# Three pairs of the third layer moved behind the next chunk's second layer, in a recommendation model's interaction kernel

## The chip, the cores and the metric

The kernel runs on one core of a Trainium2 chip. The metric is the device time of one execution in microseconds (us). Five engines of the core work side by side and meet at semaphores: TensorE (PE in the rows, PEld its weight loads), VectorE (DVE), ScalarE (ACT), GpSimd (POOL), and SyncE (SP), which here only starts DMA transfers.

## What is computed

For each of 2048 examples, 39 embedding rows of 16 numbers are gathered from 39 tables. Three interaction layers follow, and then three small dense layers. Cut to what matters:

```
def _L0_rec_ref(inputs, w0, w1, w2, b0, b1, b2):
    B, F0, D = (256, 39, 16)
    x0 = inputs
    xk = inputs
    params = [(w0, b0), (w1, b1), (w2, b2)]
    n_layers = len(params)
    direct = []
    for idx, (W, b) in enumerate(params):
        z = jnp.einsum('bhd,bkd,hks->bsd', x0, xk, W) + b[None, :, None]
        z = jax.nn.relu(z)
        if idx != n_layers - 1:
            half = z.shape[1] // 2
            xk = z[:, :half, :]
            direct.append(z[:, half:, :])
        else:
            direct.append(z)
    logit = jnp.sum(jnp.concatenate(direct, axis=1), axis=-1)
    return logit
e = jnp.stack([tbl_0[ids[:, 0]], ..., tbl_38[ids[:, 38]]], axis=1)
z = _L0_rec_ref(e, L0_rec_w0, L0_rec_w1, L0_rec_w2, L0_rec_b0, L0_rec_b1, L0_rec_b2)
h = jnp.concatenate([z, dense_ctx], axis=1)
h = jnp.maximum(h @ W_top1 + b_top1, 0.0)
h = jnp.maximum(h @ W_top2 + b_top2, 0.0)
y = h @ W_top3
```

Layer idx needs the first half of the outputs of layer idx-1 for the same examples, so the three layers of one piece of the batch can't run side by side.

## The kernel before

**Tiling.** The batch goes in 16 blocks of 128 examples, and a block in 4 chunks (k = 0 to 3). A chunk is 4 of the 16 embedding positions for 128 examples, 512 columns. A pass over one chunk is called a step; there are 64. The loop over the blocks runs as a hardware loop, with the first and the last block written out.

**Pairs.** The sum over h and k of a layer is cut into tiles of up to 128 products (rows) of 512 columns, and two tiles make a pair, the unit of work. Layers 1 and 2 have 10 pairs each, layer 0 has 4 (the last of them one tile). For each pair VectorE multiplies a piece of x0 by xk (`multiply`), and TensorE multiplies the products by the weights into the layer's sum, in the PSUM tile `acc` (`accumulate`, the matmuls of line 756). There are three kinds of pair:

- F: VectorE writes plain float32 (`zF`), and TensorE multiplies with float32 weights, four weight loads a pair.
- D: VectorE writes to PSUM (`zD`), ScalarE rounds a copy (`hiD`, line 544), VectorE subtracts it to get the rest (`loD`, line 693), and TensorE makes six matmuls: `hiD` with `wL` and `wH` for both tiles, `loD` with `wH` for both.
- P: VectorE writes to SBUF (`zP`), ScalarE rounds (`hiP`, line 539), and GpSimd subtracts (`loP`, line 432). The six matmuls are those of D.

The buffers are rings: `RF, RPZ, RPH, RPL, RDH, RDL = 2, 3, 3, 2, 2, 2` for `zF`, `zP`, `hiP`, `loP`, `hiD`, `loD`; `zD` is one.

**Between the layers.** When TensorE has made the last matmul of a layer, ScalarE reads `acc` (`maps`): twice 64 rows into the next layer's `xk1` or `xk2` (line 556), and the other half into `sum01` or `dir01` (line 561); of layer 2 it takes all rows (line 566). `acc` has two banks, which the layers take in turn. VectorE can't begin a layer before its `xk` is written.

**Order.** Each step works layer 1 of its chunk, then layer 0 of the next chunk, then layer 2 of its own: `LAYERS = (1, 0, 2)`. The order within them stands in tables written by hand: `VECTOR` (VectorE's multiplies, with `l` for `loD`), `TENSOR` (TensorE's, `h3` for the rounded part of pair 3 or a whole F pair, `l3` for its rest), `SCALAR_AT` and `POOL_AT` (beside which pair other tasks stand) and `SLOTS` (how many gathers GpSimd issues behind each of its `loP`). In a step there are 8 F, 7 D and 9 P pairs. Each engine works its own list strictly in order.

**Loads.** The embedding block, transposed, is written by SyncE to a scratch array in HBM (line 337, `x0_scratch`, five copies) and read back in the layouts that VectorE needs: `rep` (line 316; ScalarE copies it to the PSUM tile `repP`, line 570) and `rot` (line 318) for layer 0, `bcA` (line 324, two buffers) for the first four pairs of layers 1 and 2, and `bcB` (line 330, one buffer in three groups) for the other six. SyncE's list in a step is: `bcA` of the next chunk, then `rep` and `rot` two chunks ahead, then the three groups of `bcB` of the next chunk, each once the third layer has read the group. In step k = 2 the next block comes in between: GpSimd's gathers (line 422) must have landed, ScalarE reorders them (line 576), TensorE transposes them in two halves (line 769), ScalarE copies each half (line 583), and SyncE writes it to the scratch array.

The small dense layers (lines 789 to 804) of a block are done in the next block's steps 1 and 3.

Of the kernel before, what the change touches and what calls it, by code (L numbers as in the profile page):

```python
# [11 lines left out]
P = 128  # L12
FIELDS = 39
D = 16
# [16 lines left out]

VECTOR = {1: "FDPFlPDFlPDFl", 0: "PFPF", 2: "DPFlDPlDPPlDFl"}

TENSOR = {
    1: "h0 h1 h2 l1 h3 l2 h4 h5 l5 h6 l4 h7 h9 h8 l8 l7",  # L40
    0: "h1 h0 l0 h3 h2 l2",
    2: "h2 h1 h0 l1 l0 h3 l3 h4 l4 h6 h5 h7 l5 h8 l6 h9 l8 l7",
}
HALF_AFTER = [1, 4]
TOP3_AFTER = 8

SCALAR_AT = {
    "maps2": (1, 4), "rep": (1, 6), "maps1": (0, 1), "top1": (0, 2), "top2": (0, 2), "embD": (2, 0),
    "dense": (2, 2), "half0": (2, 3), "half1": (2, 5), "top3": (2, 7), "maps0": (2, 8),
}  # L50
POOL_AT = {
    "finish2": (1, 3), "add2": (0, 0), "add01": (0, 2),
}
RF, RPZ, RPH, RPL, RDH, RDL = 2, 3, 3, 2, 2, 2
# [4 lines left out]

# [7 lines left out]
]  # L67
LATE_SLOTS, EARLY_FROM = 21, 23
EARLY = sum(SLOTS[EARLY_FROM:])

LAYERS = (1, 0, 2)
PAIRS = {layer: [(kind, VECTOR[layer].replace("l", "")[:p].count(kind))
                 for p, kind in enumerate(VECTOR[layer].replace("l", ""))] for layer in LAYERS}
ORDER = {layer: [(x[0], int(x[1:])) for x in TENSOR[layer].split()] for layer in LAYERS}
BEFORE = {kind: {layer: sum(VECTOR[x].count(kind) for x in LAYERS[:LAYERS.index(layer)]) for layer in LAYERS}
          for kind in "FDP"}
PER_STEP = {kind: sum(VECTOR[x].count(kind) for x in LAYERS) for kind in "FDP"}
AHEAD = {kind: VECTOR[0].count(kind) for kind in "FDP"}


def tiles_of(layer, pos):

    return 1 if layer == 0 and pos == 3 else 2


def build(nc, ins, y_out):
# [3 lines left out]
    with ExitStack() as ctx:  # L90
# [21 lines left out]
        n_f = sum(tiles_of(layer, p) for layer in LAYERS for p, (kind, _) in enumerate(PAIRS[layer]) if kind == "F")  # L112
# [72 lines left out]
        s_out = sem("s_acc_read")  # L185
# [13 lines left out]
        class Step:  # L199
# [5 lines left out]
            def n(self, kind, layer, i):  # L205

                cut = AHEAD[kind] if self.tail and layer == 2 else 0
                return AHEAD[kind] + PER_STEP[kind] * self.k + BEFORE[kind][layer] + i - cut

# [3 lines left out]
            def stage(self, layer):  # L213

                return 1 + 3 * self.k + {1: 0, 0: 1, 2: 2}[layer] - (1 if self.tail and layer == 2 else 0)

            def steps(self):

                return self.b * STEPS + self.k

        class Ahead(Step):
# [5 lines left out]
            def n(self, kind, layer, i):  # L227
                return i

            def stage(self, layer):  # L230
                return 0

            def steps(self):
                return -1

# [6 lines left out]
        def multiplied(st, layer, pos):  # L242

            kind, i = PAIRS[layer][pos]
            return {"F": s_mulF, "D": s_mulD, "P": s_mulP}[kind], st.count(kind, st.n(kind, layer, i) + 1)
# [168 lines left out]
        def _(pool):  # L414
# [34 lines left out]
            for i in range(AHEAD["P"]):  # L449
                low(Ahead(), 0, i)  # L450
# [446 lines left out]
```

## Time and profile before

| | us |
|---|---|
| median of 3 runs | 2703.98 (2703.33 to 2707.79) |
| the profiled execution, own time | 2710.85 |
| its span, first to last instruction | 2709.0 |
| TensorE matmul busy | 2468.3 (91%) |
| VectorE busy | 2270.5 (84%) |
| GpSimd busy | 2142.0 (79%) |
| ScalarE busy | 1457.0 (54%) |
| DMA queue of SyncE, share of the 16 DMA engines' time | 53.4% |

In rows of busy time by stretch, each engine's microseconds stand with its count of instructions in brackets. Busy shares are means over the whole span, start and end included. Three engines are over three quarters busy, so no single share names the limit. For that one looks at single steps, at which engine waits there, and for whom. A weight load (PEld) is issued beside the matmul before it, so the distance from one load to the next is what a matmul takes on TensorE.

### The profile page before, as it was taken

What the parts mean: (1) busy time and instruction counts of PE and PEld (TensorE: products, weight loads), DVE (VectorE), ACT (ScalarE), POOL (GpSimd) and SP (SyncE); (2) the same over time, 40 slices, a digit from 0 to 9 for tenths busy, and PEclk for the clock granted to TensorE, in tenths of its full rate; (3) what the DMA queues carried; (4) which work ended last, traced back from release to release, by engine and by line L of the source; (5) the groups of instructions that cost most, each with busy time, mean ns of one, the idle gap of its engine ahead of it and who ended that gap; (6) DMA issues with size and microseconds to landing.
All of it is one profiled execution on the core that took longest, in us unless ns stands there. A gap on an engine that the chain in (4) does not pass through costs nothing.

```text
span 2709.0 us, 32846 instructions
## 1 busy us (share of the span) xinstructions
PE 2468.3 (91%) x8912; PEld 1636.4 (60%) x8912; DVE 2270.5 (84%) x2001; ACT 1457.0 (54%) x1737; POOL 2142.0 (79%) x1379
## 2 busy tenths in 40 slices
PE   0799989999998999999999999999989999999998
PEld 0465656656565666656656566666656656566665
DVE  0688879989888988889889788988889989888995
ACT  1455545655555555555645555555555645555553
POOL 5687878878787887878878787877878878788754
PEclk9999999999999999999999899999999999999998
DMA  3837646465555647555465555547456466555541
GB/s 101 277 114 240 200 159 214 137 235 198 196 187 189 203 149 242 179 191 201 144 236 190 188 195 191 203 147 241 161 191 218 126 231 213 169 199 188 206 159 47
DMA packets 277373, 504.63 MB, mean 186 GB/s; under 512 B 24688, under 2 KB 35408, under 8 KB 277088
## 3 DMA queue, kind: packets, MB, share of 16 engines
q1 hardware_dynamic: 256960, 499.02, 53.4%
q0 software_dynamic: 20384, 5.26, 1.9%
q8 instruction: 13, 0.21, 0.0%
q14 instruction: 16, 0.13, 0.0%
HBM read 478.64 MB, written 25.57 MB: 186 GB/s over the span
## 4 chain that ended last, share of the span: by engine, by line
PE 44%; issue 23%; POOL 23%; DMA 6%; DVE 2%; SPq 1%; ACT 1%; POOLq 0%; DVEq 0%; ACTq 0%
PE acc L756 40%; POOL loP L432 12%; POOL emb L422 9%; DMA bcB<-x_scratch 3%; DMA x_scratch<-x0T 2%; PE misc L789 1%; POOL sum L485 1%; PE misc L790 1%; DVE loD L693 1%; POOL sum L489 1%; DVE zP L681 0%; SPq L337 0%; DVE zD L685 0%; PE misc L769 0%; SPq L316 0%
## 5 line engine op out<-in xcount | busy, mean ns | idle before, releaser
L432 POOL TENSOR_TENSOR loP<-zP,hiP 128x1024 fp32r<-128x1024 f32 (+1 forms) x576 | 1377.1, 2396 | 386.6 <-ACT hiP L539 371.8
L756 PE MATMUL acc<-zF,wF 128*128 128x512 f32 (+2 forms) x1920 | 935.4, 607 | 23.6 <-DVE zF L678 23.6
L539 ACT ACTIVATE hiP<-zP 128x1024 fp32r<-128x1024 f32 (+1 forms) x576 | 602.7, 1057 | 538.5 <-DVE zP L681 526.9
L422 POOL DMA_INDIRECT emb<-in_tbl,ids_sb x637 | 608.8, 956 | 149.4 <-issue 122.4
L544 ACT ACTIVATE hiD<-zD 128x1024 fp32r<-128x1024 f32 x448 | 460.2, 1027 | 416.3 <-DVE zD L685 288.3
L756 PE MATMUL acc<-hiP,wL 128*128 128x512 f32 (+1 forms) x1152 | 540.3, 469 | 44.3 <-ACT hiP L539 44.3
L693 DVE TENSOR_TENSOR loD<-zD,hiD 128x1024 fp32r<-128x1024 f32 x448 | 547.0, 1221 | 16.9 <-ACT hiD L544 16.7
L756 PEld LDWEIGHTS acc<-zF,wF 128*128 128x128 f32 (+2 forms) x1920 | 367.7, 194 | 293.4 <-issue 246.5
L756 PE MATMUL acc<-loP,wH 128*128 128x512 f32 (+1 forms) x1152 | 430.8, 455 | 70.1 <-POOL loP L432 67.5
L756 PE MATMUL acc<-hiP,wH 128*128 128x512 f32 (+1 forms) x1152 | 458.6, 398 | 0.0
L681 DVE TENSOR_TENSOR zP<-bcB,xk 128x1024 f32<-128x1024 f32 x320 | 382.6, 1212 | 64.1 <-DMA bcB<-x_scratch 63.8
L756 PE MATMUL acc<-hiD,wL 128*128 128x512 f32 x896 | 412.4, 460 | 0.2 <-ACT hiD L544 0.2
L756 PE MATMUL acc<-hiD,wH 128*128 128x512 f32 x896 | 357.6, 399 | 0.0
L756 PE MATMUL acc<-loD,wH 128*128 128x512 f32 x896 | 311.2, 429 | 38.8 <-DVE loD L693 38.8
L756 PEld LDWEIGHTS acc<-loP,wH 128*128 128x128 f32 (+1 forms) x1152 | 211.3, 191 | 214.9 <-POOL loP L432 120.2
L685 DVE TENSOR_TENSOR zD<-bcA,xk 128x1024 f32<-128x1024 f32 x192 | 235.6, 1227 | 125.6 <-ACT xk L556 123.4
L685 DVE TENSOR_TENSOR zD<-bcB,xk 128x1024 f32<-128x1024 f32 x256 | 313.8, 1226 | 4.4
L756 PEld LDWEIGHTS acc<-hiP,wL 128*128 128x128 f32 (+1 forms) x1152 | 220.8, 192 | 142.1 <-ACT hiP L539 56.3
L678 DVE TENSOR_TENSOR zF<-bcA,xk 128x1024 f32<-128x1024 f32 x192 | 233.7, 1217 | 74.8 <-PE acc L756 50.5
L678 DVE TENSOR_TENSOR zF<-bcB,xk 128x1024 f32<-128x1024 f32 x192 | 232.8, 1212 | 53.2 <-DMA bcB<-x_scratch 53.1
L756 PEld LDWEIGHTS acc<-hiP,wH 128*128 128x128 f32 (+1 forms) x1152 | 220.9, 192 | 88.2 <-issue 46.6
L556 ACT ACTIVATE xk<-acc,columns 64x512 f32<-64x512 f32 x256 | 166.5, 650 | 170.2 <-PE acc L756 165.3
(47 smaller groups left out, 1627.1 us busy)
## 6 DMA issues: line engine op xcount, KB each, us to landing
bcB<-x_scratch SPq DMA_DIRECT2D x192, 1024.0 KB, 5.5
bcA<-x_scratch SPq DMA_DIRECT2D x128, 1024.0 KB, 9.4
rot<-x_scratch SPq DMA_DIRECT2D x64, 1792.0 KB, 7.6
x_scratch<-x0T SPq DMA_DIRECT2D x64, 390.0 KB
rep<-x_scratch SPq DMA_DIRECT2D x192, 78.0 KB
emb<-in_tbl,ids_sb POOLq DMA_INDIRECT x637
bcA<-in_w_rows SPq DMA_DIRECT2D x2, 1280.0 KB, 9.3
wt<-in_W_top SPq DMA_DIRECT2D x2, 512.0 KB, 11.0
```

The source lines that it names most:

```text
L422: pool.indirect_dma_start(emb[:, field, :], None, ins[f"tbl_{field}"][:, :], bass.IndirectOffsetOnAxis(ap=ids_sb[:, field:field + 1], axis ...
L432: nc.gpsimd.tensor_tensor(loP[:rows, n % RPL, :, :], zP[:rows, n % RPZ, :, :], hiP[:rows, n % RPH, :, :].bitcast(F32), ALU.subtract).then_ ...
L485: nc.gpsimd.tensor_tensor(sum2[:, :], sum2[:, :], dir2[:, :], ALU.add).then_inc(s_add2, 1)
L489: nc.gpsimd.tensor_tensor(sum01[:, :], sum01[:, :], dir01[:, :], ALU.add).then_inc(s_add01, 1)
L539: nc.scalar.activation(hiP[:rows, n % RPH, :, :], zP[:rows, n % RPZ, :, :], ACT.Copy).then_inc(s_hiP, 1)
L544: nc.scalar.activation(hiD[:rows, n % RDH, :, :], zD[:rows, :, :], ACT.Copy).then_inc(s_hiD, 1)
L556: nc.scalar.activation(xk[h * HALF:(h + 1) * HALF, :], src[0:HALF, :], ACT.Relu, bias=bias[0:HALF, layer:layer + 1]).then_inc(ready, 1)
L678: nc.vector.tensor_tensor(zF[:rows, n % RF, 0:tiles, :], x0, xk, ALU.mult).then_inc(s_mulF, 1)
L681: nc.vector.tensor_tensor(zP[:rows, n % RPZ, 0:tiles, :], x0, xk, ALU.mult).then_inc(s_mulP, 1)
L685: nc.vector.tensor_tensor(zD[:rows, 0:tiles, :], x0, xk, ALU.mult).then_inc(s_mulD, 1)
L693: nc.vector.tensor_tensor(loD[:rows, n % RDL, :, :], zD[:rows, :, :], hiD[:rows, n % RDH, :, :].bitcast(F32), ALU.subtract).then_inc(s_loD, 1)
L756: mm = nc.tensor.matmul(acc[:, stage_n % 2, :], w, x, start=begin and t == 0, stop=end and t == len(terms) - 1)
```

## The change

A step is now cut into four segments, worked in the order `"0", "H", "1", "T"`: layer 0 of the next chunk, the first seven pairs of layer 2 of this chunk (H, the head), layer 1 of the next chunk, and the last three pairs of layer 2 of this chunk (T, the tail). Before the loop, layers 0 and 1 of the first chunk are worked; the last step has H and T alone.

- One P pair of a step becomes an F pair: 9 F, 7 D and 8 P.
- `acc` has three banks, one for each layer. For it, `repP` is given up: `rep` is copied into the PSUM tile of `xk1`, once the last multiply of layer 1 has read that.
- `zP` and `hiP` are rings of four.
- Layer 2 takes its pairs in another order (`ORDER2`: first the six of `bcB`, then the four of `bcA`). `bcB` of the next chunk is loaded during H, first in SyncE's step; `rep`, `rot` and `bcA` are loaded two chunks ahead. In step k = 2 both halves of the next block are written to the scratch array in one place, ahead of `rep` and `rot`.
- `maps` of layer 1 waits until the last multiply of T has read `xk2`.
- The tables of tasks and gathers are new throughout.

```diff
-VECTOR = {1: "FDPFlPDFlPDFl", 0: "PFPF", 2: "DPFlDPlDPPlDFl"}
+SEGMENTS = ("0", "H", "1", "T")
+VECTOR = {
+    "0": "PFPF",
+    "H": "DPlDPlFDFl",
+    "1": "DFPlPDFlFDPFl",
+    "T": "FDPl",
 }
...
+TENSOR = (
+    "top2 dense 0h1 top1 0h0 0h2 Hh1 0h3 Hh0 Hh2 0l0 Hl0 Hl2 half0 0l2 Hh3 top3 Hh4 Hh5 Hh6 Hl5 "
+    "half1 Hl1 1h1 1h0 1h2 Hl3 1h3 1l0 1h5 1l2 1h6 1h4 1l3 1h7 1l4 1h8 1h9 1l8 1l7 Th0 Th1 Th2 Tl1 "
+    "Tl2"
+).split()
...
-RF, RPZ, RPH, RPL, RDH, RDL = 2, 3, 3, 2, 2, 2
+RF, RPZ, RPH, RPL, RDH, RDL = 2, 4, 4, 2, 2, 2
...
+ORDER2 = [4, 5, 6, 7, 8, 9, 0, 1, 2, 3]
...
-        acc = ps("acc", [P, 2, CHUNK])
-        xk1 = ps("xk1", [P, CHUNK])
+        acc = ps("acc", [P, 3, CHUNK])
+        xk1 = ps("rep_or_xk1", [P, CHUNK])
         xk2 = ps("xk2", [P, CHUNK])
-        repP = ps("repP", [P, CHUNK])
...
                     if not is_tail(b, k):
-
-                        s, v = multiplied(st, 2, DOUBLE - 1)
-                        used, written = in_registers(sp, v - PER_STEP[PAIRS[2][DOUBLE - 1][0]], 32 * nb + 32)
-                        wait_count(sp, s, used)
-                        sp.wait_ge(s_x0w[nk // 2], written)
-                        load_bcA(nb, nk)
+                        for q in range(GROUPS_B):
+                            s, v = multiplied2(st, DOUBLE + 2 * q + 1)
+                            used, written = in_registers(sp, v, 32 * nb + 32)
+                            sp.wait_ge(s, used)
+                            if q == 0 and nk % 2 == 0:
+                                sp.wait_ge(s_x0w[nk // 2], written)
+                            load_bcB(nb, nk, q)
...
                         sp.wait_ge(s_gather, gathered(b + 1))
                         load_ids(b + 2)
-                        sp.wait_ge(s_trout, 3 * b + 4)
-                        write_x0(b + 1, 0)
+                        for g in range(HALVES):
+                            sp.wait_ge(s_trout, 3 * b + 4 + g)
+                            write_x0(b + 1, g)
...
                         load_rot(rb, rk)
-                    if not is_tail(b, k):
-                        for q in range(GROUPS_B):
-                            sp.wait_ge(*multiplied(st, 2, DOUBLE + 2 * q + 1))
-                            load_bcB(nb, nk, q)
-                            if q == 0 and k == 2 and not last(b):
-                                sp.wait_ge(s_trout, 3 * b + 5)
-                                write_x0(b + 1, 1)
+                        sp.wait_ge(*multiplied2(st, DOUBLE - 1))
+                        load_bcA(rb, rk)
...
+                    if layer == 1 and st.steps() >= 0:
+                        act.wait_ge(*multiplied(st, "T", len(PAIRS["T"]) - 1))
                     for h in range(2):
...
-            def rep_to_psum(c):
+            def rep_to_psum(c, st=None):
+                if st is not None:
+                    act.wait_ge(*multiplied(st, "1", len(PAIRS["1"]) - 1))
                 act.wait_ge(s_rep_in, 48 * c + 48)
-                nc.scalar.activation(repP[:ROWS0, :], rep[:, :], ACT.Copy).then_inc(s_rep, 1)
+                nc.scalar.activation(xk1[:ROWS0, :], rep[:, :], ACT.Copy).then_inc(s_rep, 1)
...
-                    wait_count(pe, s_out, 12 * st.b + stage_n - 1)
+                    wait_count(pe, s_out[layer], st.steps() + (1 if layer < 2 else 0))
```

Of the table of ScalarE's tasks, three entries come up later: `"embD": ("H", 3)` (the reordering of the gathered block stands behind the third rounding of H), `"half1": ("1", 4)` and `"rep": ("1", 6)`.

Two places show what moved. The first is VectorE, from the last pairs of layer 1 to the start of layer 2, where it meets the newly written `xk2` (`xk` in the rows; `bcB` and `bcA` are the x0 tiles). Before:

```order
L681 TENSOR_TENSOR zP<-bcB,xk 128x1024
L685 TENSOR_TENSOR zD<-bcB,xk 128x1024
L678 TENSOR_TENSOR zF<-bcB,xk 128x1024
L693 TENSOR_TENSOR loD<-zD,hiD 128x1024
L681 TENSOR_TENSOR zP<-rot,repP 117x1024
L678 TENSOR_TENSOR zF<-rot,repP 117x1024
L681 TENSOR_TENSOR zP<-rot,repP 117x1024
L678 TENSOR_TENSOR zF<-rot,repP 78x512
L685 TENSOR_TENSOR zD<-bcA,xk 128x1024
L681 TENSOR_TENSOR zP<-bcA,xk 128x1024
```

And now, from the last pairs of layer 1 (`rep_or_xk` is the shared tile) over T and layer 0 to H:

```order
L719 TENSOR_TENSOR zP<-bcB,rep_or_xk 128x1024
L716 TENSOR_TENSOR zF<-bcB,rep_or_xk 128x1024
L731 TENSOR_TENSOR loD<-zD,hiD 128x1024
L716 TENSOR_TENSOR zF<-bcA,xk 128x1024
L723 TENSOR_TENSOR zD<-bcA,xk 128x1024
L719 TENSOR_TENSOR zP<-bcA,xk 128x1024
L731 TENSOR_TENSOR loD<-zD,hiD 128x1024
L719 TENSOR_TENSOR zP<-rot,rep_or_xk 117x1024
L716 TENSOR_TENSOR zF<-rot,rep_or_xk 117x1024
L719 TENSOR_TENSOR zP<-rot,rep_or_xk 117x1024
L716 TENSOR_TENSOR zF<-rot,rep_or_xk 78x512
L723 TENSOR_TENSOR zD<-bcB,xk 128x1024
```

Between the last `loD` of layer 1 and the first multiply that needs the new `xk2` stood four instructions; now it is eight, four of them on the old `xk2`.

The second is SyncE's list from the start of step k = 2, with the writes of the next block (`x_scratch<-x0T`). Before:

```order
L324 DMA bcA<-x_scratch 128x4x512 x2
L305 DMA ids_sb<-in_ids 128x39
L337 DMA x_scratch<-x0T 39x5x512 x2
L316 DMA rep<-x_scratch 39x512 x3
L318 DMA rot<-x_scratch 128x7x512
L330 DMA bcB<-x_scratch 128x4x512
L337 DMA x_scratch<-x0T 39x5x512 x2
L330 DMA bcB<-x_scratch 128x4x512 x2
```

Now, the same step:

```order
L360 DMA bcB<-x_scratch 128x4x512 x3
L335 DMA ids_sb<-in_ids 128x39
L367 DMA x_scratch<-x0T 39x5x512 x4
L346 DMA rep<-x_scratch 39x512 x3
L348 DMA rot<-x_scratch 128x7x512
L354 DMA bcA<-x_scratch 128x4x512 x2
```

All three groups of `bcB` now stand ahead of the writes; `rep` and `rot` of the next block stand behind both halves' writes instead of one half's.

## Rows read from the trace of the kernel before

**Rows 1.** The cores: span, mean granted TensorE clock.

```profile
core 0: 2709.0 us, clock 0.969
```

**Rows 2.** One block by step: length; PE, PEld, DVE, ACT, POOL busy; clock; DMA share.

```profile
1327.40:1372.50 45.10, 39.51 (x134) 25.31 (x133) 35.48 (x33) 24.02 (x28) 33.26 (x20) 0.92 0.59 199
1372.50:1410.50 38.00, 37.94 (x148) 25.47 (x147) 35.31 (x33) 22.31 (x27) 33.45 (x23) 1.00 0.59 195
1410.50:1448.90 38.40, 35.86 (x128) 23.48 (x127) 35.33 (x33) 21.54 (x24) 33.94 (x25) 1.00 0.57 193
1448.90:1488.80 39.90, 39.90 (x155) 27.61 (x154) 35.30 (x33) 22.57 (x28) 32.38 (x21) 1.00 0.56 185
sum 161.40, PE 153.20 PEld 101.88 DVE 141.42 ACT 90.44 POOL 133.03; mean PE 38.30 PEld 25.47 DVE 35.36 ACT 22.61 POOL 33.26
```

**Rows 3.** One tile (`repP`): its copies, one a step, first and last start.

```profile
L570 ACT ACTIVATE repP<-rep x64: 601/602/604, 68.3 to 2626.2; 117x512 f32<-117x512 f32 x64
```

**Rows 4.** Waits of TensorE's weight loads, 100.9:2627.4: total us, times, longest.

```profile
PEld acc L756 <- POOL loP L432: 118.8, 116, 3.9
PEld acc L756 <- ACT hiP L539: 55.4, 34, 4.2
PEld acc L756 <- DVE loD L693: 48.7, 15, 4.9
```

**Rows 5.** Timeline of weight loads without a wait: start, duration, what.

```profile
1309.38 0.19 PEld L756 LDWEIGHTS acc<-hiD,wL 128*128 128x128 f32 x1
1309.61 0.19 PEld L756 LDWEIGHTS acc<-hiD,wH 128*128 128x128 f32 x1
...
1313.66 0.19 PEld L756 LDWEIGHTS acc<-zF,wF 128*128 128x128 f32 x1 [0.24 <-issue]
1314.09 0.19 PEld L756 LDWEIGHTS acc<-zF,wF 128*128 128x128 f32 x1 [0.24 <-issue]
```

**Rows 6.** Timeline of POOL in step k = 0: gathers and a `loP`.

```profile
1425.69 0.96 POOL L422 DMA_INDIRECT emb<-in_tbl,ids_sb  x1 [0.16 <-issue]
1426.95 0.95 POOL L422 DMA_INDIRECT emb<-in_tbl,ids_sb  x1 [0.30 <-issue]
1427.92 2.38 POOL L432 TENSOR_TENSOR loP<-zP,hiP 128x1024 fp32r<-128x1024 f32 x1
```

**Rows 7.** Timeline of DVE behind step k = 2: idle before, and what ended it.

```profile
1359.85 1.22 DVE L681 TENSOR_TENSOR zP<-bcB,xk 128x1024 f32<-128x1024 f32 x1 [4.13 <-DMA bcB<-x_scratch]
...
1365.62 1.22 DVE L678 TENSOR_TENSOR zF<-bcB,xk 128x1024 f32<-128x1024 f32 x1 [3.40 <-DMA bcB<-x_scratch]
```

**Rows 8.** Timeline of SyncE's DMA issues in the same place.

```profile
1347.84 1.39 SPq L316 DMA_DIRECT2D rep<-x_scratch  x3
...
1350.60 1.35 SPq L337 DMA_DIRECT2D x_scratch<-x0T  x2
1352.20 3.56 SPq L330 DMA_DIRECT2D bcB<-x_scratch  x2
```

**Rows 9.** Busy time and granted clock behind the first of those waits (columns of rows 2).

```profile
1362.00:1366.00 4.00, 3.69 (x8) 2.48 (x8) 0.60 (x2) 1.77 (x3) 3.33 (x2) 0.57 1.04 391
```

**Rows 10.** DMA issues: times, KB each, median us to landing.

```profile
rot<-x_scratch SPq DMA_DIRECT2D x64, 1792.0 KB, 7.6
```

**Rows 11.** Waits of DVE, 100.9:2627.4: total us, times, longest.

```profile
DVE zD L685 <- ACT xk L556: 117.5, 62, 3.9
```

**Rows 12.** Timelines in step k = 2: last gather, SyncE's next ids, writing of `xk2`, `embD`.

```profile
1329.35 0.96 POOL L422 DMA_INDIRECT emb<-in_tbl,ids_sb  x1 [0.16 <-issue]
...
1331.88 0.35 SPq L305 DMA_DIRECT2D ids_sb<-in_ids  x1
...
1331.25 1.33 ACT L556 ACTIVATE xk<-acc,columns 64x512 f32<-64x512 f32 x2 [1.55 <-PE acc L756]
...
1334.28 1.35 ACT L576 ACTIVATE embD<-emb 128x624 f32<-128x624 f32 x1
```

**Rows 13.** Costliest groups of the page: count, busy us, mean ns, idle before.

```profile
L544 ACT ACTIVATE hiD<-zD 128x1024 fp32r<-128x1024 f32 x448 | 460.2, 1027 | 416.3 <-DVE zD L685 288.3
```

More of the change, by code:

```diff
@@ L184, in build @@
         s_usedD = sem("s_usedD")
-        s_out = sem("s_acc_read")
+        s_out = [sem(f"s_acc{layer}_read") for layer in range(3)]
         s_xk1 = sem("s_xk1_ready")
@@ L486, in task @@
                     if name == "add01" and k > 0:
[L487 removed]
+                        for layer in range(2):
+                            pool.wait_ge(s_out[layer], STEPS * b + k + 1)
                         wait_count(pool, s_add01, 3 * b + k - 1)
@@ L603, in task @@
                     st = Step(b, k, is_tail(b, k))
-                    if name == "maps2" and not (first(b) and k == 0):
-                        before = Step(b, k - 1) if k else Step(b - 1, STEPS - 1)
+                    before = None if first(b) and k == 0 else Step(b, k - 1) if k else Step(b - 1, STEPS - 1)
+                    if name == "maps1":
+                        maps(before or Ahead(), 1, b, k)
+                    if name == "maps2" and before:
                         maps(before, 2, before.b, before.k)
+                    if name == "maps0" and not is_tail(b, k):
+                        maps(st, 0, *st.following())
+                    if name == "rep" and not (last(b) and k >= STEPS - 2):
+                        rep_to_psum(st.steps() + 2, st)
                     if name == "top3" and k == 3 and not first(b):
@@ L612, in task @@
                         fields_side_by_side(b + 1)
-                    if name == "rep" and not is_tail(b, k):
-                        rep_to_psum(st.steps() + 1)
-                    if name == "maps1":
-                        maps(st, 1, b, k)
                     if name == "top1" and k == 1 and not first(b):
@@ L721, in body @@
                     st = Step(b, k, is_tail(b, k))
-                    for layer in LAYERS:
-                        if not (layer == 0 and is_tail(b, k)):
-                            run_layer(st, layer, st.steps() + 1)
+                    for seg in SEGMENTS:
+                        if st.has(seg):
+                            run_segment(st, seg)
             run(dve, body)
@@ L752, in accumulate @@
                 pe.wait_ge(ready, st.count(kind, n + 1))
-                terms = [(x[:rows, weight(layer, pos, j)[1], :], z[:, j, :])
-                         for j in range(tiles_of(layer, pos)) for x in weights]
+                terms = [(x[:rows, weight(seg, pos, j)[1], :], z[:, j, :])
+                         for j in range(tiles_of(seg, pos)) for x in weights]
                 for t, (w, x) in enumerate(terms):
-                    mm = nc.tensor.matmul(acc[:, stage_n % 2, :], w, x, start=begin and t == 0,
+                    mm = nc.tensor.matmul(acc[:, layer, :], w, x, start=begin and t == 0,
                                           stop=end and t == len(terms) - 1)
```

302 lines of the change are left out of this document (161 added, 141 removed), and 8 rows, old and new, of the table SLOTS.

## The prediction

> **What bounds the kernel now.** I read the views in this order: the clock, one block step by step, who waits for whom, and then single places. `repP` is copied once a step, first at 68.3 and last at 2626.2 us [rows 3], so a step takes (2626.2 - 68.3) / 63 = 40.6 us. The rest, some 150 us of start and end, does the same work after the change. Step by step [rows 2] a block takes 161.4 us, and its steps 45.1, 38.0, 38.4 and 39.9: the one from k = 2 on is the odd one. TensorE is busy 38.30 us of the mean step, VectorE 35.36, GpSimd 33.26. So TensorE is nearest to the limit, VectorE is close behind, and GpSimd, whose issue pauses of 0.15 to 0.30 us between gathers come on top [rows 6], is close behind that. ScalarE (22.61) has room.
>
> Where does TensorE stand still? Its weight loads waited 118.8 us for GpSimd's `loP`, 55.4 for ScalarE's `hiP` and 48.7 for VectorE's `loD` [rows 4]: 222.9 us, 3.5 a step. The last two have one cause. Behind step k = 2 VectorE waits 4.13 and then 3.40 us for `bcB` [rows 7], 7.5 us once a block; 15 such waits of TensorE for `loD` average 3.2 us. The reason is SyncE's list: two groups of `bcB` are issued only after the second pair of writes, at 1352.20, when the half they wait behind has been copied, written and loaded [rows 8]. Right behind that stall TensorE runs at a granted clock of 0.57 for 4 us [rows 9], which is mostly its lower level, 1.2 GHz, and makes 8 loads in that time. The mean granted clock is 0.969 [rows 1]: 0.031 x 2709 = 84 us of TensorE's time is lost to the lower level, part of it while it waits anyway.
>
> **The change part by part**, against the profiled execution (2710.85 us; the median, 2703.98, is 7 us less).
>
> (a) One P pair becomes F. GpSimd loses one `loP` of 2.38 us [rows 6] a step, 64 x 2.38 = 152 us of its list, and the rounded copies may now stand four deep. GpSimd's list falls from 33.3 to 30.9 us busy a step, while TensorE's grows: it gets the slack that it lacked. I take back 100 of the 118.8 us. Bounds: 50 (if half of the waits come from when `hiP` is ready, not from GpSimd's load) and 118.8.
>
> (b) The price of that pair is TensorE's. Without a wait its loads stand 0.23 us apart in a D or P pair and 0.43 us in an F pair [rows 5]. Six by 0.23 is 1.38 us, four by 0.43 is 1.72: 0.34 us more a step, +22 us. This work lies on the path, since TensorE sets the end. VectorE's count is unchanged: 24 multiplies and 7 `loD` before and after.
>
> The Trainium skill (Perfetto Trace Analysis, Identifying the Most-Contended Engine) would judge TensorE by the busy share of its weight loads, not of its matmuls. In the 38.0 us step that share is 25.47 / 38.0, 67% [rows 2]; by that rule a third of TensorE is free, and an F pair with four loads would be cheaper than a P pair with six, by 2 x 0.19 = 0.38 us: -24 us in place of +22. In this step, though, the loads follow each other at the distances above with hardly a pause, and each distance is a matmul's length. So the trace speaks against the rule here; the sum goes by distances.
>
> (c) `bcB` now leads SyncE's step and waits only for multiplies of H. All three groups are issued before the writes, and their first user is layer 1, nine VectorE instructions or more (10 us at 35.36 / 31 = 1.14 [rows 2]) behind the multiply that frees a group; a larger load, `rot`, takes 7.6 us to landing [rows 10]. So the 7.5 us wait of VectorE goes, and with it nearly all of 55.4 + 48.7 = 104.1 us: I take back 98. Bounds: 50 (if what then is late is `rot`, below) and 104.
>
> (d) The lower clock goes with the stalls before it. Eight loads at 0.23 us are 1.8 us of work in the 4 us of rows 9, so each such stretch costs 1 to 2 us, and the longer ones more. I take back 40 of 84; bounds 0 and 84.
>
> (e) Hand-over between layers. VectorE waits 117.5 us for `xk2` [rows 11], 1.9 a step. That doesn't all show on TensorE, so I book no separate gain, but it is what allows (a) and (c) to be kept. In the new order eight instructions (some 8.6 us) stand between layer 1 and H instead of four, against a chain of TensorE's end of layer 1, then ScalarE's 1.33 us for `xk2` [rows 12]. TensorE has T and most of layer 0 to do meanwhile. At the other boundary, `xk1` to layer 1, `maps` of layer 0 stands behind the last rounding of H; VectorE has two instructions left then, 2.3 us, against 1.03 of rounding [rows 13] + 1.33 + two hand-overs. I price that at 0.3 us a step, +19; bounds 0 and 60. The shared tile adds a wait: `rep` may be copied only after layer 1's last multiply. Behind it in ScalarE's list stand T's two roundings; T begins with an F pair that needs none, which covers the 0.60 us copy.
>
> (f) Step k = 2. `embD` stands behind the third rounding of H, about eight VectorE instructions after the start of layer 0: some 10 us. The last gather it needs stands behind GpSimd's second `loP` of the same layer 0: two `loP` and two gathers after that start, 8 to 9 us, and it lands about 2.5 us later (issue at 1329.35, SyncE let go at 1331.88 [rows 12]). So ScalarE waits some 1 us, more if GpSimd lags by a gather of 1.26 us. I take 1.2 us a block, +18; bounds 0 and 75 (5 us a block).
>
> Sum: -100 + 22 - 98 - 40 + 19 + 18 = -179, so 2532 us profiled and **2525 us** for the median. That is 37.8 us a step, against 36.2 that TensorE would need without any wait (40.6 - 3.5 of waits - 84 / 64 = 1.3 of clock + 0.34, rounded up) and 35.4 of VectorE: 1.6 us of waits a step remain, where there are 3.5 now.
>
> **The rivals.**
>
> *All waits go.* -118.8 + 22 - 104 and 60 of the 84 us of clock make -261, so 2443; with a few waits left, 2455. For it: rows 4 name the causes and all are touched. Against: two engines at about 95% of a step, with rings of two between them, hardly meet without a pause. Chance 0.10.
>
> *The next block's path costs more.* The late gather of (f) at 4 to 5 us a block, and TensorE stops long enough there that the clock falls as now: 15 x 3.5 + 25 = about 75 more than forecast, 2600. For it: `embD`, `half0` and the following `maps` of layer 0 stand in one chain, and TensorE's list has them in order. Against: GpSimd has the most slack in k = 3, and less in k = 1 and 2. Chance 0.20.
>
> *VectorE sets the pace.* It is idle 161.4 - 141.4 = 20 us a block now. If the new boundaries cost it the same 20 us, the block stays at 161 and the time at about 2700. Against: 7.5 of the 20 were `bcB`, and 1.9 a step the `xk2` that now has eight instructions of cover. Chance 0.03.
>
> *Slower: ScalarE stuck at `rep`.* In k = 2 `rep` of the next block is issued behind both writes, and ScalarE's copy of it stands ahead of T's roundings. If it lands late, T, its `loD` and layer 0 all stop. Second half copied, then writes (1.35 us of issue), `rep` (1.39) [rows 8], and a landing of at most `rot`'s 7.6: some 10 us, of which ScalarE has 3 to 5 us of other rounding. To eat up 179 us in 15 blocks it must stop for 12 us each time; the rows give at most 5 to 7. At 14 us it would be about 2735. Chance 0.03.
>
> *The weight-load rule.* If TensorE had a third to spare, the F pair would save 24: 2525 - 46 = about 2480. The Trainium skill's page named above would have it so. Chance 0.02, by rows 5.
>
> **How the numbers follow.** The forecast has 0.62, with 2490 to 2565 as its own range. Runs of this kernel can tell about 0.2% (5 us) from no change. Faster: 0.62 + 0.10 + 0.20 + 0.02 and a third of VectorE's case, 0.95. Same: 0.02. Slower: 0.03. The range is 2470 to 2605: it leaves out most of "all waits go", the two cases near or above the old time, and the worse half of the late gather.
>
> **What would show it.** After the change I expect a mean step of 37 to 38.5 us by the copies of `rep`; TensorE's waits for `loP` under 40 us in all; no DVE wait for `bcB` over 1 us; a mean granted clock of 0.98 or more; VectorE's wait for `xk2` near nothing and a small one for `xk1`. Wrong would be the forecast if TensorE's waits come back under another name, `hiP` or `embD` above all, in step k = 2; if `rot` or `rep` ends VectorE's waits there; or if the `loP` waits stay, which would mean that GpSimd was late because of when its input came, not because of its load.

## The result, and the profile after

The changed kernel takes 2580.43 us (median of 4 runs, 2579.03 to 2582.62) against 2705.89 for the kernel before (4 runs), a ratio of 0.9533 (95% interval 0.9512 to 0.9554): 125 us less, where 179 were forecast. The time is 55 us above the predicted 2525, inside the stated range (2470 to 2605) and 15 us above the range that the forecast gave itself (2490 to 2565). The profiled execution took 2580.07 us, its span 2578.3.

The cores view, and one tile by its instructions (the copies of `rep`, whose PSUM tile is now called `rep_or_xk`), answer [rows 1, 3].

```profile
core 0: 2578.3 us, clock 0.984
```

```profile
L604 ACT ACTIVATE rep_or_xk<-rep x64: 601/602/605, 67.6 to 2494.5; 117x512 f32<-117x512 f32 x64
```

The mean step is (2494.5 - 67.6) / 63 = 38.5 us, 2.1 less than before. One block by step, k = 2 first, answers [rows 2] (length; then busy time of PE, PEld, DVE, ACT, POOL; granted clock; DMA share; GB/s):

```profile
1264.30:1308.10 43.80, 40.25 (x142) 26.36 (x140) 35.34 (x33) 22.78 (x27) 32.91 (x22) 0.96 0.68 215
1308.10:1343.70 35.60, 35.60 (x139) 24.01 (x138) 35.16 (x32) 21.37 (x26) 29.12 (x21) 1.00 0.61 197
1343.70:1379.40 35.70, 35.70 (x127) 23.64 (x126) 35.07 (x33) 20.59 (x23) 31.16 (x21) 1.00 0.64 207
1379.40:1418.80 39.40, 39.40 (x149) 26.48 (x148) 35.16 (x33) 21.62 (x27) 30.45 (x20) 1.00 0.57 188
sum 154.50, PE 150.95 PEld 100.50 DVE 140.73 ACT 86.36 POOL 123.64; mean PE 37.74 PEld 25.12 DVE 35.18 ACT 21.59 POOL 30.91
```

In three of the steps TensorE is busy from end to end. The step behind k = 2 isn't: 43.8 us long, 3.55 of them without TensorE. It is 8 us longer than the step that follows it. The view of waits over the whole run (engine and line that waits, what ended the wait; total us, times, longest) answers [rows 4, 7, 11]:

```profile
PEld acc L797 <- POOL loP L460: 8.2, 8, 2.1
PEld acc L797 <- ACT hiP L569: 4.1, 8, 1.2
DVE zD L723 <- ACT xk L588: 3.7, 2, 2.1
DVE zD L723 <- ACT rep_or_xk L588: 24.1, 53, 7.4
ACT embD L610 <- DMA emb<-in_tbl,ids_sb: 123.5, 16, 33.0
PE misc L806 <- ACT embD L610: 110.4, 16, 54.9
```

All that the change aimed at is gone: 118.8 us of `loP` waits are 8.2, 55.4 of `hiP` are 4.1, and no wait of TensorE for `loD` and none of VectorE for `bcB` is left. A new wait is there, once a block: ScalarE waits for the gathered embedding (`emb`), and TensorE for `embD`. The longest of the 16 is the start of the program (33.0 and 54.9 us); the other 15 make 90.5 and 55.5 us.

That wait by its instructions, in timelines of GpSimd, SyncE, ScalarE, TensorE's loads and TensorE (start, duration, engine, line, operation; in brackets the idle time before and what ended it):

```profile
1274.37 0.96 POOL L450 DMA_INDIRECT emb<-in_tbl,ids_sb  x1 [0.16 <-issue]
```

```profile
1270.78 7.66 SPq L360 DMA_DIRECT2D bcB<-x_scratch  x3
1280.31 0.35 SPq L335 DMA_DIRECT2D ids_sb<-in_ids  x1
```

```profile
1280.26 1.34 ACT L610 ACTIVATE embD<-emb 128x624 f32<-128x624 f32 x1 [5.88 <-DMA emb<-in_tbl,ids_sb]
```

```profile
1281.71 0.42 PEld L806 LDWEIGHTS misc<-ident,embD 128*78 128x78 f32 x4 [3.98 <-issue]
```

The last gather is issued at 1274.37, and its data are there at 1280.26: 5.9 us. Before it was 1329.35 to 1331.88, 2.5 us [rows 12]. What differs is the traffic. Over the landing, busy time by stretch reads, first in the kernel before and then in the changed one (the column before the last is the DMA engines' busy share):

```profile
1329.35:1331.88 2.53, 2.53 (x11) 1.74 (x10) 2.11 (x3) 0.98 (x2) 2.52 (x3) 1.00 0.06 3
```

```profile
1274.40:1277.40 3.00, 3.00 (x14) 2.29 (x13) 3.00 (x4) 0.00 (x0) 2.24 (x3) 1.00 0.85 238
1277.40:1280.30 2.90, 0.77 (x4) 0.29 (x2) 1.63 (x2) 0.04 (x1) 2.35 (x1) 1.00 0.92 291
```

Before, the DMA engines were nearly empty (0.06) while the gather landed. Now the three groups of `bcB`, 1 MB each, are issued in the same 7 us (1270.78 on), and the engines are nearly full (0.85 and 0.92).

### The profile page after: what moved, and what is told of

It reads as the page before. It is cut to its first block, busy times and chain, and to the rows that moved or that the text cites. A ratio compares the mean times of both kernels' runs of the same rounds, so it can differ in the third digit from the quotient of the medians.

```text
span 2578.3 us, 32218 instructions
## 1 busy us (share of the span) xinstructions
PE 2429.3 (94%) x8784; PEld 1610.3 (62%) x8784; DVE 2256.6 (88%) x2000; ACT 1391.1 (54%) x1673; POOL 1991.9 (77%) x1317
## 4 chain that ended last, share of the span: by engine, by line
PE 83%; POOL 6%; DMA 4%; issue 3%; ACT 2%; DVE 1%; SPq 0%; POOLq 0%; ACTq 0%; DVEq 0%
PE acc L797 78%; POOL loP L460 3%; DMA emb<-in_tbl,ids_sb 3%; POOL emb L450 3%; PE misc L829 2%; PE misc L837 1%; PE misc L830 1%; DMA rot<-x_scratch 1%; ACT embD L610 1%; PE misc L806 1%; DVE zF L716 0%; ACT hiP L569 0%; PE misc L844 0%; SPq L346 0%; DVE zP L719 0%
## 5 line engine op out<-in xcount | busy, mean ns | idle before, releaser
L460 POOL TENSOR_TENSOR loP<-zP,hiP 128x1024 fp32r<-128x1024 f32 (+1 forms) x512 | 1224.2, 2395 | 402.6 <-PE acc L797 259.6
L797 PE MATMUL acc<-zF,wF 128*128 128x512 f32 (+2 forms) x2176 | 1040.4, 598 | 22.9 <-DVE zF L716 22.9
L797 PE MATMUL acc<-hiD,wL 128*128 128x512 f32 x896 | 481.0, 537 | 0.0
L797 PE MATMUL acc<-hiP,wL 128*128 128x512 f32 (+1 forms) x1024 | 429.4, 419 | 3.0 <-ACT hiP L569 2.8
L723 DVE TENSOR_TENSOR zD<-bcB,xk 128x1024 f32<-128x1024 f32 x192 | 234.8, 1223 | 5.9 <-ACT xk L588 3.7
L719 DVE TENSOR_TENSOR zP<-rot,rep_or_xk 117x1024 f32<-117x1024 f32 x128 | 155.3, 1214 | 91.8 <-DMA rot<-x_scratch 91.8
L716 DVE TENSOR_TENSOR zF<-bcB,rep_or_xk 128x1024 f32<-128x1024 f32 x192 | 233.0, 1214 | 0.0
L797 PEld LDWEIGHTS acc<-hiD,wL 128*128 128x128 f32 x896 | 168.8, 188 | 102.7 <-issue 75.6
L797 PEld LDWEIGHTS acc<-hiD,wH 128*128 128x128 f32 x896 | 168.9, 189 | 101.5 <-issue 76.4
L797 PEld LDWEIGHTS acc<-loD,wH 128*128 128x128 f32 x896 | 168.6, 188 | 63.7 <-issue 30.6
```

The costliest lines, as they stand in the source:

```text
L460: nc.gpsimd.tensor_tensor(loP[:rows, n % RPL, :, :], zP[:rows, n % RPZ, :, :], hiP[:rows, n % RPH, :, :].bitcast(F32), ALU.subtract).then_ ...
L716: nc.vector.tensor_tensor(zF[:rows, n % RF, 0:tiles, :], x0, xk, ALU.mult).then_inc(s_mulF, 1)
L719: nc.vector.tensor_tensor(zP[:rows, n % RPZ, 0:tiles, :], x0, xk, ALU.mult).then_inc(s_mulP, 1)
L723: nc.vector.tensor_tensor(zD[:rows, 0:tiles, :], x0, xk, ALU.mult).then_inc(s_mulD, 1)
L797: mm = nc.tensor.matmul(acc[:, layer, :], w, x, start=begin and t == 0, stop=end and t == len(terms) - 1)
```

## The experiments

The chips of the experiments gave 2707 to 2709 us for the kernel before.

### Is it the gather, and is it `bcB` that makes it late?

**Two gathers earlier.** The changed kernel, with the two gathers of step k = 2 that stood behind layer 0's `loP` taken out, and two more put into step k = 3. A block's gathers are issued in one order, which begins in step k = 2 of the block before (from slot `EARLY_FROM` on) and runs on through k = 3; with two more there, the whole list moves forward, and the last gather now stands at the end of k = 1. The sum of gathers stays.

```diff
-    1, 1, 0, 0, 3, 2, 2, 2,
-    0, 1, 2, 0, 1, 2, 0, 0,
+    0, 0, 0, 0, 3, 2, 2, 2,
+    1, 1, 2, 0, 1, 2, 1, 0,
 ]
-LATE_SLOTS, EARLY_FROM = 18, 20
+LATE_SLOTS, EARLY_FROM = 16, 20
```

> The changed kernel with the two gathers of step k = 2 that stood behind layer 0's loP moved into the block's other steps, so that the last gather the next block's embD needs is issued at the end of step k = 1, about 7 us earlier. Theory: what is left of TensorE's waits (some 4 us a block at the transposes, and the lower clock behind them) is only the late gather; embD then waits for nothing, the mean granted clock goes to about 0.99, and the time falls by 15 x 5 us or more, from 2580 to 2490 to 2510. Rival: rot of the next block, for which VectorE waits 2.5 us in the same step, is next in line and takes the place; then the time stays above 2550.

Measured: 2507.25 us, ratio 0.9257 (0.9239 to 0.9274). Busy time by step of one block, k = 2 first (columns as above):

```profile
1231.70:1270.30 38.60, 38.60 (x142) 25.27 (x141) 35.30 (x33) 22.84 (x27) 31.03 (x20) 1.00 0.77 244
1270.30:1305.80 35.50, 35.50 (x139) 24.04 (x138) 35.09 (x32) 21.37 (x26) 30.97 (x23) 1.00 0.60 197
```

The step falls from 43.8 to 38.6, 5.2 us, and TensorE is busy through all of the block (149.1 of 149.1 us). The late gather costs the changed kernel 73 us, and this is the fastest version here. Of its waits for `loP`, which come up again below, little is left:

```profile
PEld acc L797 <- POOL loP L460: 16.7, 8, 3.6
```

**`bcB` behind the gathers.** The gathers stay where the change put them; in k = 2 SyncE issues `bcB` only once they have landed.

```diff
+                    if k == 2 and not last(b):
+                        sp.wait_ge(s_gather, gathered(b + 1))
+                        load_ids(b + 2)
                     if not is_tail(b, k):
                         for q in range(GROUPS_B):
...
-                        sp.wait_ge(s_gather, gathered(b + 1))
-                        load_ids(b + 2)
```

> The changed kernel, with SyncE's wait for the gathers in step k = 2 placed ahead of the three groups of bcB, so that no bcB load is in flight when the last gather lands; the gather is issued when it was. Theory 'landing': the gather took 5 to 6 us because it shared the DMA engines with bcB; then it lands in about 2.5 us, TensorE's wait at the transposes falls from 4 to about 1 us, and the time to 2520 to 2545. Rival 'late issue': the gather is late because GpSimd issues it late; then the wait stays at 4 us and the time at 2575 to 2590, or more where bcB itself comes late.

Measured: 2516.51 us, 0.9296 (0.9278 to 0.9313). Timelines of GpSimd, ScalarE and SyncE in one block:

```profile
1248.56 0.96 POOL L451 DMA_INDIRECT emb<-in_tbl,ids_sb  x1 [0.16 <-issue]
```

```profile
1251.12 1.40 ACT L611 ACTIVATE embD<-emb 128x624 f32<-128x624 f32 x1 [2.55 <-DMA emb<-in_tbl,ids_sb]
```

```profile
1251.17 0.35 SPq L335 DMA_DIRECT2D ids_sb<-in_ids  x1
1251.78 1.61 SPq L360 DMA_DIRECT2D bcB<-x_scratch  x3
```

The gather, issued at the same place of the list, lands in 2.56 us again, and 64 of the 73 us come back. So the gather's place was nearly right, as the prediction had it; its landing was not. The gain was larger than expected (2520 to 2545): ScalarE's wait of 2.55 us hardly shows on TensorE, which is busy 39.12 of this step's 39.4 us.

### What the order of SyncE's loads is worth alone

**Only the second writes behind `bcB`,** in the kernel before.

```diff
-                            if q == 0 and k == 2 and not last(b):
+                            if q == GROUPS_B - 1 and k == 2 and not last(b):
                                 sp.wait_ge(s_trout, 3 * b + 5)
                                 write_x0(b + 1, 1)
```

> The kernel before with one part of the change alone: in step k = 2 the second half's write to the scratch array stands behind all three groups of bcB. Theory: VectorE's 7.5 us of waits for bcB go, with them TensorE's waits for hiP and loD (104 us) and the half clock behind them (some 25): 2580 to 2610. Rival: bcA and rot of the next block, now later, are waited for instead: 2670 or more.

Measured: 2638.52 us, 0.9742 (0.9724 to 0.976), between the two ranges. Waits over the run:

```profile
DVE zP L681 <- DMA bcB<-x_scratch: 62.8, 15, 5.4
PEld acc L756 <- ACT hiP L539: 54.5, 36, 3.5
DVE zF L678 <- DMA bcB<-x_scratch: 8.9, 15, 1.6
PEld acc L756 <- DVE loD L693: 10.0, 13, 1.1
```

One of the two waits of [rows 7] is gone and with it the wait for `loD`; the other stays at 62.8 / 15 = 4.2 us, and `hiP` with it. The first group of `bcB` still stood behind `rep` and `rot`, which wait for the first writes.

**All of `bcB` first,** ahead of `rep`, `rot` and the second writes, in the kernel before, and in step k = 2 alone.

```diff
-                    if not (last(b) and k >= STEPS - 2):
-
+                    def rot_ahead():
                         s, v = multiplied(st, 0, 3)
...
+                    if k != 2 and not (last(b) and k >= STEPS - 2):
+                        rot_ahead()
                     if not is_tail(b, k):
                         for q in range(GROUPS_B):
...
-                            if q == 0 and k == 2 and not last(b):
-                                sp.wait_ge(s_trout, 3 * b + 5)
-                                write_x0(b + 1, 1)
+                    if k == 2 and not last(b):
+                        rot_ahead()
+                        sp.wait_ge(s_trout, 3 * b + 5)
+                        write_x0(b + 1, 1)
```

> The kernel before, with all three groups of bcB of step k = 2 ahead of rep, rot and the second half's write (in the earlier run the first group still stood behind rep and rot). Theory: the second wait of VectorE goes too, TensorE's waits for hiP and loD fall from 104 to under 20 us: 2575 to 2605. Rival: rot of the next block is then late by as much: 2630 or more.

Measured: 2573.11 us, 0.9487 (0.9462 to 0.9512), 2 us below the theory's range. Cores and waits:

```profile
core 0: 2573.2 us, clock 0.991
```

```profile
PEld acc L758 <- POOL loP L434: 119.2, 117, 4.2
PEld acc L758 <- ACT hiP L541: 5.5, 22, 0.4
PEld acc L758 <- DVE loD L695: 0.7, 2, 0.4
```

Both waits go, and so does most of the lower clock (0.991), while `loP` stays untouched at 119.2 us. This one edit gives 139 us by the ratio, as much as the whole change.

### Where the waits for `loP` came from

**One P pair fewer, in the order of before.** Layer 2's fourth P pair becomes F, with rings of four for `zP` and `hiP`. The lists of the other engines follow, and the gathers behind the lost `loP` go to the slot before it.

```diff
-VECTOR = {1: "FDPFlPDFlPDFl", 0: "PFPF", 2: "DPFlDPlDPPlDFl"}
+VECTOR = {1: "FDPFlPDFlPDFl", 0: "PFPF", 2: "DPFlDPlDPFlDFl"}
...
-RF, RPZ, RPH, RPL, RDH, RDL = 2, 3, 3, 2, 2, 2
+RF, RPZ, RPH, RPL, RDH, RDL = 2, 4, 4, 2, 2, 2
```

> The kernel before with one part of the change alone: one P pair of layer 2 becomes F, with rings of four for zP and hiP (its gathers go to the neighbouring slot). Theory: TensorE's waits for loP (119 us) come from GpSimd's load; they fall below 50 us, TensorE's work grows by 22, and the time falls to 2640 to 2670. Rival: they come from the hand-over between the layers, which stays; then the loP waits stay near 119 and the time is 2715 to 2730, slower than before.

Measured: 2728.37 us, 1.0068 (1.0044 to 1.0092): slower by 0.7%, which is clear of the noise. Waits, the last line from the kernel before:

```profile
PEld acc L756 <- POOL loP L432: 116.7, 116, 4.3
POOL loP L432 <- ACT hiP L539: 534.1, 202, 23.2
POOL loP L432 <- ACT hiP L539: 371.8, 173, 23.5
```

TensorE's waits are the same to 2 us, and GpSimd, with less to do, waits 534.1 us for its input in place of 371.8. So GpSimd's load over a whole step doesn't make these waits. Whether its load at one place does, this run doesn't tell. In the kernel before, 106 of some 120 us of these waits stand at four `loP` in a row: the two of layer 0 and the first two of layer 2 behind them. Three of the four in a step k = 0, in a timeline of TensorE's loads:

```profile
1420.80 0.30 PEld L756 LDWEIGHTS acc<-loP,wH 117*128 117x128 f32 x2 [1.21 <-POOL loP L432]
1425.58 0.30 PEld L756 LDWEIGHTS acc<-loP,wH 128*128 128x128 f32 x2 [0.91 <-POOL loP L432]
1430.36 0.30 PEld L756 LDWEIGHTS acc<-loP,wH 128*128 128x128 f32 x2 [1.71 <-POOL loP L432]
```

The pair that became F is layer 2's last P pair, behind all four; TensorE waited 2.2 us for its `loP` in the whole run. And the steps are not alike: those from k = 0 have 69 us of the waits, with six gathers behind these four `loP`; the others have 8 (k = 1), 26 and 15 us, with five, two and three gathers. The meeting of the layers is the same in every step, so it can't be the whole reason either; nor is the count of gathers, since k = 1 has five and the least waits (there TensorE has more work of its own, 155 matmuls where k = 0 has 128 [rows 2]). The old order with the six gathers of k = 0 moved elsewhere was not run.

**The same, without the stall for `bcB`:** the last two edits together.

> Kernel before, with two edits together: in step k = 2 all three groups of bcB are issued ahead of rep, rot and the second writes (which alone gave 2573 us, with 119 us of TensorE's waits for loP left), and one P pair a step of layer 2 becomes F, with rings of four (which alone gave 2728, with 117 us of these waits left). Theory: the loP waits of the old order come from where the layers meet, not from GpSimd's load, also once the stall for bcB is gone; then only the price of the F pair is added, about 22 us: 2585 to 2605, with loP waits of 100 us or more. Rival: the load did count, but the stall for bcB hid it (behind a stall GpSimd has caught up or is late whatever its load): loP waits under 50 us and 2490 to 2530, about the time of the changed kernel with its two gathers moved (2507), without the new order of the layers.

Measured: 2594.36 us, 0.9583 (0.9567 to 0.9599), clock 0.994. Waits:

```profile
PEld acc L758 <- POOL loP L434: 118.5, 118, 4.3
```

The stall had hidden nothing: this pair's `loP` doesn't count without it either. Against the kernel with all of `bcB` first, 21 us more: the price of the F pair.

**Nine P pairs in the new order.** The kernel with the two gathers moved, and T's F pair made P again (TensorE's list to match); the additional slots for gathers are empty.

```diff
-    "T": "FDPl",
+    "T": "PDPl",
```

> The version with the gathers moved (2507 us), with the F pair of T made a P pair again: 8 F, 7 D and 9 P as before, rings of four kept. Theory: TensorE's own work is the limit, GpSimd has 7 us a step to spare, so the 0.34 us a step that the F pair costs come back: 2480 to 2492. Rival 'load': GpSimd's ninth loP makes TensorE wait for loP again: 2510 to 2600.

Measured: 2634.43 us, 0.9722 (0.9698 to 0.9746), slower than either range. Waits:

```profile
PEld acc L797 <- POOL loP L460: 144.8, 85, 6.5
```

**The same, with the gathers spread:** nine, twelve, eight and ten a step, at most two behind one `loP`. The sum over the block stays at 39, but the count of each step changes too (from ten, twelve, nine and eight).

```diff
-    3, 1, 1, 1, 2, 0, 2, 0, 0,
-    3, 0, 2, 1, 0, 2, 3, 1, 0,
-    0, 0, 0, 0, 3, 2, 2, 2, 0,
-    1, 1, 2, 0, 1, 2, 1, 0, 0,
+    1, 1, 1, 1, 1, 1, 1, 1, 1,
+    2, 1, 1, 2, 1, 1, 2, 1, 1,
+    0, 0, 0, 0, 2, 2, 2, 1, 1,
+    1, 1, 1, 1, 1, 1, 1, 2, 1,
```

> The kernel with nine P pairs (2634 us), with its gathers spread more evenly: at most two behind any loP, 9, 12, 8 and 10 in the four steps instead of 10, 12, 9 and 8. Theory 'bunching': the new loP waits stood in steps k = 2 and 3, behind the nine gathers at the end of k = 2; evenly spread, GpSimd keeps up, and the time is 2490 to 2530. Rival 'total': nine loP of 2.4 us and some ten gathers of 1.26 us a step are 34 us and more with the sums, too near TensorE's 35.5 wherever they stand; 2560 or more.

Measured: 2540.45 us, 0.9385 (0.9358 to 0.9412), between the two ranges. Waits:

```profile
PEld acc L797 <- POOL loP L460: 78.9, 58, 4.0
```

So in the new order GpSimd's load does count: one `loP` more a step costs 127 us with the gathers in bunches and 33 with them spread (F's price of about 21 us saved, in both). These are not the waits of the old order: 110 of the 144.8 us, and 68 of the 78.9, stand at T's last `loP`, right behind the pair that was added.

### Order and size of the other parts

**T straight behind H** (`SEGMENTS = ("0", "H", "T", "1")`, TensorE's list to match), so that the layers stand as before; gathers moved.

> The version with the gathers moved (2507 us), with the segments in the order 0, H, T, 1: the three pairs of T stand before the next chunk's layer 1 again, so that layer 2 is in one piece and four instead of eight VectorE instructions cover the writing of xk2. Theory 'hand-over': TensorE's waits for loP in the kernel before came from the late xk2, and not from GpSimd's load; then VectorE's waits for xk2 come back at 1 to 2 us a step, TensorE's waits (loP or hiP) rise by 1 to 3 us a step, and the time to 2580 to 2690. The rep copy, which T covered, adds up to 1 us a step of this. Rival 'load': GpSimd has one loP less either way, so the waits stay away and the time stays at 2500 to 2540.

Measured: 2697.34 us, 0.9959 (0.9944 to 0.9974), 7 us above the theory's range. Waits:

```profile
DVE zD L722 <- ACT xk L587: 80.0, 49, 5.4
PEld acc L796 <- ACT hiP L568: 94.4, 76, 2.0
PEld acc L796 <- DVE zF L715: 58.4, 15, 4.2
PEld acc L796 <- POOL loP L459: 38.2, 50, 6.1
DVE zP L718 <- DMA rot<-x_scratch: 163.6, 16, 51.4
```

The wait for `xk2` comes back (80.0 us), as the theory has it, but 163.6 - 51.4 (the start) = 112 us are `rot`, 7.5 us a block, which the theory did not speak of. Behind `rot` VectorE makes layer 0's first products, and TensorE waits 58.4 us for one of them (`zF`, about once a block). Its waits for `hiP` and `loP` are 132.6 us, where the kernel with gathers early has 21.6: 111 us more, or 1.7 a step, as the theory has it. How much of that is the hand-over through `xk2` and how much ScalarE's copy of `rep`, which T no longer covers, this run doesn't part. The waits for `loP` themselves stay at 38.2 us, a third of those of the old order.

**Two banks for three layers.** Layers 0 and 1 share a bank of `acc`; gathers moved.

```diff
-        acc = ps("acc", [P, 3, CHUNK])
+        acc = ps("acc", [P, 2, CHUNK])
...
-                src = acc[:, layer, :]
+                src = acc[:, layer // 2, :]
...
-                    wait_count(pe, s_out[layer], st.steps() + (1 if layer < 2 else 0))
+                    wait_count(pe, s_out[(1, 0, 2)[layer]], st.steps() + (1, 2, 0)[layer])
```

> The version with the gathers moved (2507 us), with layers 0 and 1 in one accumulation bank and layer 2 in the other: two banks as before. A layer's first matmul then waits until ScalarE has read the layer before it in that bank. Theory: the hand-over through xk orders these anyway, so the third bank is worth under 5 us: 2500 to 2512. Rival: the begin of layer 0 waits for the reading of layer 1, about 2 us a step: 2540 or more.

Measured: 2510.86 us, 0.9265 (0.9244 to 0.9286). The bank per layer is worth nothing that can be told from the 2507 of the kernel with gathers moved.

**A ring of two for `zP`** (`RPZ` 2 in place of 4); gathers moved.

> The version with the gathers moved (2507 us), with zP a ring of two instead of four (hiP stays four). Theory: eight P pairs a step need the depth because VectorE writes P products two to three pairs ahead of GpSimd; with two it waits for loP, and the time rises to 2540 to 2640. Rival: the depth only has to divide 32, the pairs of a block, and is worth nothing: 2502 to 2512.

Measured: 2543.47 us, 0.9394 (0.9368 to 0.9421). Waits:

```profile
DVE zP L719 <- POOL loP L460: 95.3, 80, 7.9
```

VectorE is stopped until GpSimd lets a buffer go. The depth is worth 36 us. A ring of three was not tried in the new order (32 P pairs a block), nor one of two for `hiP`.

## Why the prediction was right in sign and 55 us short

The runs form a chain from the kernel before to the changed one, so that its terms can be set beside measured differences. Ratios are taken at 2706 us, and each ratio has an interval of 4 to 7 us to either side.

| Step of the chain | measured, us | terms of the sum | booked, us |
|---|---|---|---|
| all of `bcB` first | -139 | (c), (d) | -98 - 40 = -138 |
| one P pair to F, deeper rings, old order | +26 | (b) | +22 |
| new order of the layers, early gathers | -88 | (a), (e) | -100 + 19 = -81 |
| the gathers where the change has them | +75 | (f) | +18 |
| sum | -126 | | -179 |

**(c) and (d), the stall and the clock: right in their sum.** The order of the loads, taken alone, gave what the two terms had together. Singly they are not parted: the waits for `hiP` and `loD` fell from 104.1 to 6.2 us, the 98 of (c), and the clock rose to 0.991, by the prediction's own reckoning 61 of its 84 us where (d) booked 40; the two overlap by some 20. The reason was half read: with the second writes alone moved, the first of VectorE's two waits stayed (62.8 us), since the place of `rep` and `rot` held `bcB` up as well. `rot` did not take the stall's place on TensorE's path: VectorE waits for it 40.6 us in the 15 blocks of after, at a point where TensorE has work in hand (the step with early gathers has the same wait and TensorE is busy in all of its 38.6 us).

**(b), the F pair: right,** 21 us by medians (26 by ratios) against 22, and 18 by the ratio in the kernel before. The Trainium skill (Perfetto Trace Analysis, Identifying the Most-Contended Engine) judges TensorE's headroom by the busy share of its weight loads, from which the prediction worked out -24. The page names a second measure beside it, MFU, which was not worked out here. The step of 35.50 us with gathers early has 24.04 us of weight loads, 68%, and TensorE does not pause in it. So the share of weight loads misleads here, and the rival built on it fell: the distances of [rows 5] gave the price.

**(a), the waits for `loP`: right in size, its reason not shown.** The prediction put them down to GpSimd's load over a step, and named as a sign against it that they might come from when its input comes. In the old order one `loP` less a step left 116.7 and 118.5 of 118.8 us, so the load of the step was not the reason; but the pair taken away lies behind the four `loP` that TensorE waits for, and the many gathers beside them in k = 0 were not tried. In the new order, with eight P pairs, 16.7 us are left, and a ninth brings 144.8, or 78.9 with spread gathers, at another place. The step of the chain in which the old waits go changes the order of the layers and the whole table of gathers at once, and no run parts these two. So the 100 us were booked for a reason that the old order doesn't bear out, and that they were nearly right may be luck.

**(e), the hand-over: on the safe side.** VectorE's wait for `xk2` fell from 117.5 to 3.7 us, and for `xk1` it is 24.1 us in 53 waits, under half a microsecond each; the view shows no wait of TensorE behind either. Part of what replaces the 19 us booked may be this: a wait in the view doesn't come back in full, because behind one TensorE's next loads stand closer. In the kernel with all of `bcB` first, in a timeline of weight loads:

```profile
1318.78 0.30 PEld L758 LDWEIGHTS acc<-loP,wH 128*128 128x128 f32 x2 [0.37 <-POOL loP L434]
1319.12 0.42 PEld L758 LDWEIGHTS acc<-loD,wH 128*128 128x128 f32 x2
```

The two loads behind the wait take 0.30 us where the next two take 0.42: 0.12 us are made up. As an estimate, for the 116 + 34 + 15 waits of [rows 4] that is about 20 us of 223.

**(f), the late gather: this step failed.** It booked 1.2 us a block (+18), with 5 us (75) as the bound; the step behind k = 2 loses 5.2 us, and the measured +75 is the bound itself. The place of the last gather was nearly right: it is issued 10.1 us behind the start of layer 0 (VectorE's first product, below), where 8 to 9 were worked out, and just when ScalarE comes for it. The size of its landing was wrong: it was taken as 2.5 us from [rows 12], a place where the DMA engines stood at 0.06.

```profile
1264.29 1.21 DVE L719 TENSOR_TENSOR zP<-rot,rep_or_xk 117x1024 f32<-117x1024 f32 x1
```

Term (c) of the same sum moved three loads of 1 MB to just that place, and the landing rose to 5.9 us. The two terms were costed as if each had the DMA engines alone. From there it went as the rival "the next block's path costs more" has it: TensorE stops for 3.98 us, and then runs at the lower level. Behind the stop, busy time by stretch reads

```profile
1282.00:1286.00 4.00, 4.00 (x12) 2.86 (x10) 2.40 (x2) 3.80 (x6) 2.42 (x2) 0.58 0.18 63
```

a granted clock of 0.58 behind the 3.98 us without a weight load, which is mostly 1.2 GHz, as in [rows 9]. That rival stood at 2600 with a chance of 0.20; the time is between it and the forecast, 20 us below it. It had the mechanism, though with another reason: GpSimd's slack, where it was the loads beside the gather. So the stated range held because it made room for this rival; the forecast itself was missed.

**The clock** (the sign was 0.98 or more) came to 0.984. By the prediction's own reckoning (0.031 x 2709 = 84 us) 0.016 x 2578 = 41 us are left, and 43 were won, beside 40 booked. Most of the rest belongs to (f): with the gathers early it is 0.994.

**The floor of 36.2 us a step** was too low, and would have misled had the forecast rested on it. The kernel with gathers early has TensorE busy in all of its 149.1 us a block, 37.3 a step. The prediction took the waits off in full, and the clock's 84 us on top, though part of both is probably the same time. That leaves "all waits go" (2455) out of reach with this work on TensorE.

**The other rivals.** VectorE did not set the pace (35.1 us busy of 37.3 with gathers early, and 35.2 of 38.6 after). ScalarE's wait for `rep` is 36.1 us in 12 waits, start included, and TensorE does not wait for it. The signs that were named came out: mean step 38.5 (37 to 38.5 forecast, the upper edge), `loP` 8.2 us (under 40), no wait for `bcB`, next to none for `xk2`. And so did the one named as the sign of an error: TensorE's waits back under the name `embD`, in step k = 2.

## What to carry to other kernels

When an edit moves large loads earlier, list what else is in flight at their new place: a landing time read from the old trace holds only for the traffic of the old trace, so read the DMA share of that stretch before and after. When a wait has two possible reasons, the releaser's load and the time its input comes, look at what the releaser itself waits for (here GpSimd itself waited 534 us for ScalarE), and cost both. And before taking load off the releaser, see at which of its instructions the waits stand: taken off behind that place, it tests nothing there. Where a change has several parts, one run for each part alone shows which earns the gain: here ten lines of load order did as much as all of it.

## What was not expected of the hardware

An indirect gather, the last of a block's, landed 2.5 us after its issue with the DMA engines at 0.06 of their time, and 5.9 us with them at 0.85 to 0.92 under three loads of 1 MB from another queue; with those loads behind it, 2.56 us again. A wait of TensorE for `loP` is partly made up by the two loads behind it (0.30 us in place of 0.42 in the rows shown). And of nine and eight `loP` a step, some 2 us on an engine that has 35, the cost was 127 us with bunched gathers and 33 with spread ones: with a ring of two for `loP`, 94 us hung on where the same 39 gathers stand.
